# Reordering the steps of each chunk, and splitting one more product tile in every second chunk

**Profile.** One profiled execution on the slowest core, in us unless ns is written; L12 is line 12 of the kernel. 1 busy time (PEld: TensorE's weight loads), 2 busy tenths in 40 slices (PEclk: granted clock), 3 DMA queues, 4 the chain that ended last, 5 costly groups with the idle time before them and its releaser, 6 DMA issues.

```text
span 154.7 us, 2226 instructions
## 1 busy us (share of the span) xinstructions
PE 144.5 (93%) x816; PEld 102.3 (66%) x816; DVE 119.5 (77%) x109; ACT 96.4 (62%) x161; POOL 27.5 (18%) x53
## 2 busy tenths in 40 slices
PE   6789999999999999999999999999999979999993
PEld 3234445666676766666666766666666869999992
DVE  3487795798978889797988879897964879998600
ACT  3113516685566966667666669665599999975300
POOL 8000071313031303304031230213000000000000
PEclk9999999999999999999999999999999999999999
DMA  4999999696676968684965878234000001000101
GB/s 152 357 359 326 380 295 347 168 364 191 239 212 210 285 185 328 142 316 121 349 221 178 292 178 317 74 89 119 0 0 0 0 4 70 0 4 0 34 0 34
DMA packets 9994, 26.85 MB, mean 174 GB/s; under 512 B 2732, under 2 KB 5804, under 8 KB 8192
## 3 DMA queue, kind: packets, MB, share of 16 engines
q1 hardware_dynamic: 7568, 22.31, 43.5%
q0 software_dynamic: 2416, 4.41, 9.1%
HBM read 23.09 MB, written 0.52 MB: 153 GB/s over the span
## 4 chain that ended last, share of the span: by engine, by line
DVE 42%; PE 27%; ACT 15%; issue 10%; DMA 4%; SPq 1%; ACTq 0%
DVE z L454 19%; DVE z_low L459 11%; ACT z_high L331 10%; DVE z_whole L454 9%; PE x_acc L553 8%; DMA x_in<-x_rows 4%; PE x_acc L622 3%; PE x_acc L621 3%; PE x_acc L620 3%; PE out_acc L620 2%; PE out_acc L622 2%; PE out_acc L621 2%; ACT late L372 2%; ACT late L383 1%; ACT p L349 1%
## 5 line engine op out<-in xcount | busy, mean ns | idle before, releaser
L331 ACT ACTIVATE z_high<-z 128x1024 fp32r<-128x1024 f32 x26 | 27.5, 1059 | 26.8 <-DVE z L454 26.8
L459 DVE TENSOR_TENSOR z_low<-z,z_high 128x1024 fp32r<-128x1024 f32 x26 | 31.9, 1226 | 14.1 <-ACT z_high L331 14.1
L454 DVE TENSOR_TENSOR z<-x_in 128x1024 f32<-128x1024 f32 x31 | 37.8, 1220 | 4.6 <-DMA x_in<-x_rows 3.1
L553 PE MATMUL x_acc<-z_whole,w_whole 128*128 128x512 f32 x64 | 30.1, 593 | 0.0
L349 ACT ACTIVATE p<-p_acc 128x320 f32<-128x320 f32 x64 | 23.9, 435 | 4.0 <-PE p_acc L599 3.7
L299 POOL DMA_DIRECT2D s_tile<-sq_high x28 | 14.2, 514 | 67.4 <-PE x_acc L575 36.9
L559 PE MATMUL x_acc<-z_high,w_high 128*128 128x512 f32 x52 | 21.9, 420 | 3.8 <-DVE z_low L459 3.7
L599 PEld LDWEIGHTS p_acc<-blocks,x1t 64*128 64x128 f32 x256 | 17.9, 187 | 6.1 <-issue 6.0
L497 DVE TENSOR_TENSOR p_low<-p,late 128x1024 fp32r<-128x1024 f32 x18 | 21.0, 1221 | 1.0 <-ACT late L383 0.9
L599 PE MATMUL p_acc<-blocks,x1t 64*128 64x160 f32 x256 | 21.7, 309 | 0.0
L560 PE MATMUL x_acc<-z_low,w_high 128*128 128x512 f32 x52 | 20.5, 394 | 0.0
(11 more groups left out here) (54 smaller groups left out, 184.8 us busy)
## 6 DMA issues: line engine op xcount, KB each, us to landing
x_in<-x_rows SPq DMA_DIRECT2D x14, 1024.0 KB, 5.4
w_in<-w SPq DMA_DIRECT2D x13, 192.0 KB, 6.2
s_tile<-sq_high POOLq DMA_DIRECT2D x28, 72.0 KB, 4.0
x_in<-x_rows SPq DMA_DIRECT2D x2, 768.0 KB, 5.5
blocks<-x_groups SPq DMA_DIRECT2D x64, 20.0 KB, 3.9
x_sq<-x_squares POOLq DMA_DIRECT2D x5, 256.0 KB, 5.9
s_tile<-sq_low POOLq DMA_DIRECT2D x14, 72.0 KB, 5.7
landed<-w SPq DMA_DIRECT2D x2, 256.0 KB, 6.1
```

What stands on the lines that cost most here:

```text
L331: act.activation(z_high[:, tiles, :], z[:, tiles, :], ACT.Copy).then_inc(high_done[s], 1)
L454: dve.tensor_tensor(to, second, first, ALU.mult).then_inc(product_done[s], 1)
L459: dve.tensor_tensor(z_low[:, tiles, :], z[:, tiles, :], z_high[:, tiles, :].bitcast(F32), ALU.subtract).then_inc(low_done[s], 1)
L553: mm = pe.matmul(acc, weights, moving, start=(t == 0), stop=False)
```

**Starting point.**

| what | before |
|---|---|
| median of 3 runs | 156.97 us |
| the profiled execution's own time | 156.87 us |
| its span in the trace | 154.7 us |
| PE busy | 144.5 us, 93% |
| DVE busy | 119.5 us, 77% |
| ACT busy | 96.4 us, 62% |
| granted TensorE clock | 1.000 |
| DVE idle just before `z_low` (L459, 26 of them), released by ACT `z_high` | 14.1 us |
| mean of one DVE product / `z_low` of 128 x 1024 | 1.22 / 1.23 us |
| mean of one ACT `z_high` of 128 x 1024 | 1.06 us |
| DVE `sq_low` / ACT copies of 128 x 512 | 0.69 / 0.6 us |

**Task.**

```python
# x_emb: 512 x 39 x 16; W0: 128 x (39*39); W1: 128 x (128*39)
x = x_emb
for W in (W0, W1):
    inter = (x[:, :, None, :] * x_emb[:, None, :, :]).reshape(B, x.shape[1] * F, D)
    x = einsum('bid,hi->bhd', inter, W)
    outs.append(x.sum(axis=-1))
return concatenate(outs, axis=-1)
```

**Change tried.** In each chunk PE now runs step 0, step 1, the turn, both pairs of groups, step 2 and the squares; before, the groups stood between step 0 and step 1, and the turn behind step 1. DVE now makes the products of step 0 and step 1, then both `z_low`, then `z_whole`; before, `z_whole` came second and the product of step 1 stood between the two `z_low`. ACT makes both `z_high` and the copy of the turn ahead of the four copies to `p`. In the chunks 3, 5, ..., 15 the second `z_whole` tile is split as well (one ACT copy and one DVE subtraction of 128 x 512) and multiplied in three float32r matmuls. In the late stage the third piece of `w1` is split behind the parts 2 and 3 of `p` rather than ahead of them.

```diff
+        def split_sixth(c):
+            return c >= WHOLE_PAIRS and (c - WHOLE_PAIRS) % 2 == 0
...
+            def high_sixth(c):
+                act.wait_ge(product_done[2], c + 1)
+                act.wait_ge(step_done[2], c)
+                act.activation(sixth_high[:, :], z_whole[:, c % 2, 1, :], ACT.Copy).then_inc(sixth_high_done, 1)
...
             for c in range(2, CHUNKS):
                 x1_to_sbuf(c - 1)
+                if split_sixth(c):
+                    high_sixth(c)
...
+                if c + 1 < CHUNKS:
+                    high(c + 1, 0)
+                    high(c + 1, 1)
+                turned_to_sbuf(c - 1)
...
-                p_to_sbuf(c - 2, 0)
-                p_to_sbuf(c - 2, 1)
-                if c + 1 < CHUNKS:
-                    high(c + 1, 0)
-                p_to_sbuf(c - 2, 2)
-                p_to_sbuf(c - 2, 3)
-                turned_to_sbuf(c - 1)
-                if c + 1 < CHUNKS:
-                    high(c + 1, 1)
-                else:
-                    late_w1_to_high(1)
+                for g in range(GROUPS):
+                    p_to_sbuf(c - 2, g)
                 if c + 2 == CHUNKS:
                     late_w1_to_high(0)
+                elif c + 1 == CHUNKS:
+                    late_w1_to_high(1)
...
             turned_to_sbuf(CHUNKS - 1)
-            late_w1_to_high(2)
             late_p_to_high(2)
             late_p_to_high(3)
+            late_w1_to_high(2)
+            late_p_to_high(4)
+            late_p_to_high(5)
...
+            def low_sixth(c):
+                dve.wait_ge(sixth_high_done, (c - WHOLE_PAIRS) // 2 + 1)
+                dve.tensor_tensor(sixth_low[:, :], z_whole[:, c % 2, 1, :], sixth_high[:, :].bitcast(F32), ALU.subtract)\
+                    .then_inc(sixth_low_done, 1)
...
                     product(c + 1, 0)
+                    if split_sixth(c):
+                        low_sixth(c)
+                    product(c + 1, 1)
...
+                    low(c + 1, 0)
+                    low(c + 1, 1)
                     product(c + 1, 2)
-                    low(c + 1, 0)
-                    product(c + 1, 1)
                 else:
+                    low_sixth(c)
                     late_w1_to_low(0)
                 if c % PER_PIECE == 0 and c // PER_PIECE < PIECES:
                     low_squares(c // PER_PIECE)
-                if c + 1 < CHUNKS:
-                    low(c + 1, 1)
             late_w1_to_low(1)
             late_p_to_low(0)
             late_p_to_low(1)
+            late_p_to_low(2)
+            late_p_to_low(3)
             late_w1_to_low(2)
...
+                    if s == 2 and split_sixth(c):
+                        pe.wait_ge(sixth_low_done, (c - WHOLE_PAIRS) // 2 + 1)
...
+                        pe.matmul(acc, w0_sixth_high[:, :], sixth_high[:, :], start=False, stop=False)
+                        pe.matmul(acc, w0_sixth_high[:, :], sixth_low[:, :], start=False, stop=False)
+                        mm = pe.matmul(acc, w0_sixth_low[:, :], sixth_high[:, :], start=False, stop=False)
...
                 pairs(c, 0)
-                if c < WHOLE_PAIRS:
-                    pairs(c, 1)
+                pairs(c, 1)
+                turn_x1(c - 1)
                 groups(c - 2, 0)
                 groups(c - 2, 2)
-                if c >= WHOLE_PAIRS:
-                    pairs(c, 1)
-                turn_x1(c - 1)
                 pairs(c, 2)
                 squares(c)
```

More of the change, by code:

```diff
@@ L103, in build @@
         w0_whole = sb("w0_whole", [P, FULL - SPLIT, H])
+        w0_sixth_high = sb("w0_sixth_high", [P, H], F32R)
+        w0_sixth_low = sb("w0_sixth_low", [P, H], F32R)
         with nc.sbuf_tensor("w1_low", [P, F * H], F32R) as w1_low:
@@ L132, in build @@
         z_whole = sb("z_whole", [P, 2, FULL - SPLIT, CW])
+        sixth_high = sb("sixth_high", [P, CW], F32R)
+        sixth_low = sb("sixth_low", [P, CW], F32R)
         s_tile = sb("s_tile", [P, 2, CW], F32R)
@@ L170, in build @@
         low_done = [sem(f"low_done{s}") for s in range(2)]
+        sixth_weights_high = sem("sixth_weights_high")
+        sixth_weights_low = sem("sixth_weights_low")
+        sixth_high_done = sem("sixth_high_done")
+        sixth_low_done = sem("sixth_low_done")
         step_done = [sem(f"step_done{s}") for s in range(4)]
@@ L398, in _ @@
                 x1_to_sbuf(c - 1)
+                if split_sixth(c):
+                    high_sixth(c)
+                if c == 2:
+                    act.wait_ge(w0_summed, 3)
+                    act.activation(w0_sixth_high[:, :], w0_whole[:, 1, :], ACT.Copy).then_inc(sixth_weights_high, 1)
+                if c + 1 < CHUNKS:
+                    high(c + 1, 0)
+                    high(c + 1, 1)
+                turned_to_sbuf(c - 1)
                 if c == 2:
@@ L423, in _ @@
             turned_to_sbuf(CHUNKS - 1)
-            late_w1_to_high(2)
             late_p_to_high(2)
             late_p_to_high(3)
+            late_w1_to_high(2)
+            late_p_to_high(4)
+            late_p_to_high(5)
             for g in range(GROUPS):
                 p_to_sbuf(CHUNKS - 1, g)
-            for part in range(4, LATE_PARTS):
+            for part in range(6, LATE_PARTS):
                 if part == LATE_HALF:
@@ L522, in _ @@
                     product(c + 1, 0)
+                    if split_sixth(c):
+                        low_sixth(c)
+                    product(c + 1, 1)
+                    if c == 2:
+                        dve.wait_ge(sixth_weights_high, 1)
+                        dve.tensor_tensor(w0_sixth_low[:, :], w0_whole[:, 1, :], w0_sixth_high[:, :].bitcast(F32),
+                                          ALU.subtract).then_inc(sixth_weights_low, 1)
+                    low(c + 1, 0)
+                    low(c + 1, 1)
                     product(c + 1, 2)
-                    low(c + 1, 0)
-                    product(c + 1, 1)
                 else:
+                    low_sixth(c)
                     late_w1_to_low(0)
@@ L534, in _ @@
             late_p_to_low(1)
+            late_p_to_low(2)
+            late_p_to_low(3)
             late_w1_to_low(2)
-            for part in range(2, LATE_PARTS):
+            for part in range(4, LATE_PARTS):
                 late_p_to_low(part)
@@ L550, in pairs @@
                     for n, t in enumerate(tiles):
-                        weights, moving = ((w0_whole[:, n, :], z_whole[:, c % 2, n, :]) if s == 2 else
-                                           (w0_in[s][:, 0, n, :], (z_first if c == 1 and s == 0 else z)[:, t, :]))
-                        mm = pe.matmul(acc, weights, moving, start=(t == 0), stop=False)
+                        if t < FULL - 1 or not split_sixth(c):
+                            weights, moving = ((w0_whole[:, n, :], z_whole[:, c % 2, n, :]) if s == 2 else
+                                               (w0_in[s][:, 0, n, :], (z_first if c == 1 and s == 0 else z)[:, t, :]))
+                            mm = pe.matmul(acc, weights, moving, start=(t == 0), stop=False)
+                    if s == 2 and split_sixth(c):
+                        pe.wait_ge(sixth_low_done, (c - WHOLE_PAIRS) // 2 + 1)
+                        if c == WHOLE_PAIRS:
+                            pe.wait_ge(sixth_weights_low, 1)
+                        pe.matmul(acc, w0_sixth_high[:, :], sixth_high[:, :], start=False, stop=False)
+                        pe.matmul(acc, w0_sixth_high[:, :], sixth_low[:, :], start=False, stop=False)
+                        mm = pe.matmul(acc, w0_sixth_low[:, :], sixth_high[:, :], start=False, stop=False)
                 else:
```

**After the run.** The kernel now needs 3.8% less time.

The kernel after takes 151.04 us (median, 150.85 to 151.30) against 156.94 us before on the same chip: a ratio of 0.9624, with a 95% interval of 0.9608 to 0.9641. The profiled execution took 151.3 us and has a span of 149.2 us, 5.5 us less than before (it is the slowest of its four, the one before the fastest of its four, so the spans differ by less than the medians); the granted clock stayed at 1.000.

A forecast was written before the change was run, and what follows sets the result against it. The prediction took DVE's loop to bound the chunks before and PE after. Gains of 3.7 + 1.2 + 0.9 = 5.8 us, less 0.5 us for new waits, led to 151.7 us, range 150.5 to 154.0.

The forecast's parts named there:

- The direction forecast: Whole kernel: faster by over 0.2%, chance 0.94; within 0.2%, 0.02; slower, 0.04.
- The loop, not PE's work, sets the time before.: Chunks before: a DVE loop repeating every 6.97 us sets the end, with about 1.1 us waiting for ACT, though PE is 93% busy.
- DVE's new order takes that wait out, and `z_low` 1 meets its deadline.: Chunks: the wait for ACT goes, DVE needs about 6.3 us, and `z_low` 1 has more than 1 us to spare.
- the `z` buffer as the way to a slower kernel: Chunks: product 1 waits for PE's step 1 in the single `z` buffer, DVE stays bound, 161.5 us; chance of slower 0.04.
- PE's chunk is 6.97 less 0.28, 6.69 us, and 0.5 us is lost to new waits.: Chunks: PE becomes the bound without its `z_low` wait; 0.5 us comes off for new waits on `z` buffers and ACT.
- the 0.28 us per chunk: Chunks before: PE's loss to the last `z_low`, 3.7 us in all, which the new order was to win back.
- the 0.5 us taken off for new waits: Deduction from the summed gain for a few new waits on `z` buffers and on ACT, which copies the turn behind both `z_high`.
- The split sixth product gives 1.2 us.: Seven chunks: three split matmuls, 0.69 us, replace two float32 ones, 0.86 us, saving 0.17 us each on PE's path.
- The later third `w1` piece gives 0.9 us in the late stage.: Late stage: splitting the piece later removes most of PE's one 1.2 us wait for `p_low`, say 0.9 us.
- The sum: Forecast gain over the whole kernel: 3.7 + 1.2 + 0.9 = 5.8 us, then 0.5 us taken off.

**Why the prediction was right, and where a step failed.**

The main cause of the 5.9 us (156.94 to 151.04 us) is that the three engines' orders, changed together, open the loop that set the length of a chunk, so that PE runs through the chunks without a wait for `z_low`. The chunks 3 to 15 took 92.4 us before and 86.3 us after. With all orders new and the sixth product left in float32 the kernel took 152.2 us: 4.7 of the 5.9 us come from orders, those of the late stage among them. The direction forecast was right and the time, 151.7 us, was near; but it was near in part by luck, as the chunks gave more than forecast and the late stage lost time where a gain was forecast.

- *The loop, not PE's work, sets the time before.* Right. The loop runs through product 0, `z_whole`, `z_low` 0, product 1, the wait for ACT's `z_high` and `z_low` 1. Between a product 0 at 72.95 us and the next at 79.92 us the chain of waits before has product 1 and then the `z_high` of ACT for which DVE waits (start us, length us):

```profile
76.52 1.15 DVE z L454
...
77.69 1.07 ACT z_high L331
```

  That is 6.97 us per chunk on DVE with 1.1 us of waiting for ACT in it, while PE is busy for 93% of the span; after the change the chain is PE's for 88%. The Trainium skill, page "Perfetto Trace Analysis", section "Identifying the Most-Contended Engine", warns that the busy share of matmuls is no good measure of how near TensorE is to its limit. This case's traces agree: PE is 93% busy before, 95% with DVE's order alone and 96% after, at 156.9, 157.2 and 151.0 us.
- *DVE's new order takes that wait out, and `z_low` 1 meets its deadline.* The wait went (14.1 us of idle ahead of `z_low`, then none), and in an unsplit chunk `z_low` 1 is done at 67.1 us, where PE's step 1 starts at 68.56 us. But the step gave DVE's order the gain and PE's order only a deadline. With DVE's order alone the kernel took 157.2 us: product 1 then waits for PE's step 1 in the single `z` buffer, and the loop through the groups takes 7.04 us. With PE's and ACT's order alone it took 163.0 us, because DVE still waits for ACT. With everything new but ACT's order it took 169.1 us. The forecast named the `z` buffer as the way to a slower kernel; it is real, and step 1 next to step 0 on PE is what avoids it. The Trainium skill, page "Perfetto Trace Analysis", section "Optimization Strategy", says that one gap repeated through a stretch, on the engine that should be saturated, can mean too few buffers. The run with DVE's order alone fits that: PE has 12 waits for `z_low`, 1.9 us, and behind them stand 11 waits of DVE for the one `z` buffer, 7.9 us; a second buffer was not tried. In the kernel after DVE keeps up with little to spare: it is busy for 72.8 of the 74 us from 32 to 106 us.
- *PE's chunk is 6.97 less 0.28, 6.69 us, and 0.5 us is lost to new waits.* Too small a gain: an unsplit chunk takes 6.62 us, 0.35 us less than before, and PE has no new wait in the chunks. A wait cost more than the idle time counted for it. Before, the start times of one chunk on PE, from step 0 to the next step 0, were these:

```profile
70.00 0.40 PE L559 MATMUL x_acc<-z_high,w_high 128*128 128x512 f32 x1
...
71.48 1.36 PE L599 MATMUL p_acc<-blocks,x1t 64*128 64x160 f32 x16
...
73.09 0.50 PE L559 MATMUL x_acc<-z_high,w_high 128*128 128x512 f32 x1 [0.25 <-DVE z_low L459]
...
73.42 0.39 PE L560 MATMUL x_acc<-z_low,w_high 128*128 128x512 f32 x1
...
74.58 0.60 PE L585 MATMUL turned<-ident,x 128*128 128x128 f32 x4
...
75.02 1.88 PE L553 MATMUL x_acc<-z_whole,w_whole 128*128 128x512 f32 x4
...
76.97 0.39 PE L559 MATMUL x_acc<-z_high,w_high 128*128 128x512 f32 x1
```

  After, in a chunk of the timeline without the split:

```profile
60.57 0.39 PE L601 MATMUL x_acc<-z_high,w_high 128*128 128x512 f32 x1
...
63.32 0.60 PE L627 MATMUL turned<-ident,x 128*128 128x128 f32 x4
...
63.85 1.36 PE L641 MATMUL p_acc<-blocks,x1t 64*128 64x160 f32 x16
...
65.14 1.98 PE L588 MATMUL x_acc<-z_whole,w_whole 128*128 128x512 f32 x4
...
67.19 0.40 PE L601 MATMUL x_acc<-z_high,w_high 128*128 128x512 f32 x1
```

  From the start of the groups to what follows them it took 73.09 - 71.48 = 1.61 us with the wait, and takes 65.14 - 63.85 = 1.29 us without: a wait counted at 0.25 us cost 0.32 us. With DVE's order alone, where step 1 followed the groups with no idle counted, it was 73.19 - 71.90 = 1.29 us too. The rest of the new order on PE nearly cancels. Step 0 and step 1 take 63.32 - 60.57 = 2.75 us together where they took 1.48 and 1.49 us, 0.22 us less; the turn takes 0.53 us and not 0.44 us, and step 2 with the squares 2.05 us and not 1.95 us, 0.19 us more. So what a change from one kind of matmul to another costs has moved, but has not gone. The 0.33 us from 73.09 to 73.42 us, where split matmuls else follow at 0.23 us, is no cost of the wait: with DVE's order alone it stands in the same place (73.19 to 73.52 us) without one. The term of the sum that was too small is thus the 0.28 us per chunk: it is 0.35 us, 0.9 us more over 13 chunks, and the 0.5 us taken off for new waits was not lost.
- *The split sixth product gives 1.2 us.* Right: without it the kernel after took 152.2 us against 151.0 us, and a split chunk is 0.18 us shorter (6.44 against 6.62 us), in seven chunks.
- *The later third `w1` piece gives 0.9 us in the late stage.* The piece does that: put early again, it makes the late stage 149.9 - 113.9 = 36.0 us long where the kernel after takes 35.0 us, and the kernel took 152.2 us. But as a forecast of the stage the step failed: the stage got 0.5 us longer (34.5 to 35.0 us). The sum had no term for what the rest of the change costs this stage: with the third piece early, as before, it takes 36.0 us against 34.5 us, 1.5 us more. On ACT the copies to `p` and the second `w1` piece stand behind the turn's copy, which waits 1.94 us for the groups; DVE waits 2.85 us for that piece, and PE 0.9 us for the first `p_low`, with 0.2 us for ACT's copy of `x_acc`. The runs narrow this down. With DVE's order alone PE has no wait for the first `p_low`; with PE's and ACT's orders alone it has the 0.87 us; with all new and only ACT's order put back, the second piece with it, 0.64 us stay (its chunks are longer, so this is no clean comparison). So ACT's order seems to be the smaller part of it. PE's order puts these groups later: they start 114.20 - 109.65 = 4.55 us ahead of the late stage and not 120.18 - 113.30 = 6.88 us. That this is the larger part was not tried by itself, and stays open.

In sum, the chunks gave 6.1 us where 4.4 us were forecast (3.7 for the waits and 1.2 for the split, less 0.5). Of the 1.7 us between them 0.9 us are the larger cost of a wait and 0.5 us the waits that did not come; 0.3 us were not traced. The late stage lost 0.5 us where a gain of 0.9 us was forecast.

**What to carry to other kernels.**

When engines work through their instructions in order and hand one buffer round, look for the loop whose length equals the period, then for the loop that would be next: with DVE's order alone the kernel traded a loop of 6.97 us for one of 7.04 us. Such an order can be a matter of all engines at once, and trying its parts one by one would have thrown each of them away: DVE's alone gave 157.2 us, PE's and ACT's 163.0 us, and all but ACT's 169.1 us, against 156.9 us before and 151.0 us together (DVE's and ACT's without PE's was not run). Less work on the busiest engine paid here once no such loop was left: the split sixth product gave 1.2 us on top of the new orders.

**What the runs showed of the hardware that was not expected.**

In the middle of one run PE's granted clock fell. With the split put into the kernel before and nothing reordered (167.0 us), split matmuls on PE started 0.23 us apart up to 83.89 us, and then at 84.31, 84.73 and 85.16 us, 0.43 us apart; PE had stood waiting 1.84 us for DVE up to 82.39 us. The windows of that run (columns: us, then busy us and instructions of PE, PEld, DVE, ACT and POOL, the granted clock, DMA share, GB/s):

```profile
80.00:84.00 4.00, 2.15 (x9) 1.35 (x8) 4.00 (x5) 1.92 (x3) 0.00 (x0) 0.98 0.60 176
84.00:85.00 1.00, 1.00 (x4) 0.81 (x3) 0.09 (x1) 0.23 (x1) 0.84 (x2) 0.50 1.12 475
85.00:86.00 1.00, 1.00 (x4) 0.35 (x5) 0.11 (x1) 0.00 (x0) 0.69 (x2) 0.50 0.89 368
```

PE was busy for 2.15 of 4 us, and then the granted clock stood at 0.50, the level of 1.2 GHz, from 84 to 86 us. It fell behind one of six such waits in this run, and not the longest: up to 37.00 us PE waited 2.42 us, was busy for 1.58 of the 4 us from 34.5 to 38.5 us, and the clock stayed at 1.00. Why it fell behind this one is not shown. In the kernel before, whose PE waits up to 0.5 us in a chunk, and in the kernel after, whose PE has no wait in the chunks, it was 1.000 in the mean of the whole span.
